# Gated cross-attention and LoRA-FFN: three of the sixteen softmax products on GpSimd, and the exponentials' rests by head

## The chip, the cores and the metric

The kernel runs on all 8 cores of one Trainium2 chip, each core on two of the sixteen batch entries, with nothing passed between cores. The time is the device time of the slowest core, in microseconds (us). Each core has TensorE (PE, matmuls), VectorE (DVE), ScalarE (ACT), GpSimd (POOL) and SyncE (SP, which here issues every DMA).

## The reference

For each of the 16 batch entries (256 rows of 256 numbers, a context of 256 rows):

```python
x = x + tanh(g_xattn) * xattn(layernorm(x), ctx)     # 16 heads of 64
#   sim  = clip(where(mask, q k^T * 64**-0.5, -max), -5, 5)
#   out  = softmax(sim) v ;  xattn = out @ Wo + bo
x = x + tanh(g_ffn) * ffn(layernorm(x))
#   top1 = argmax(x @ gate_W^T + gate_b)             # 8 experts
#   inter = relu(x @ wi_W^T + wi_b + lora[top1](x)) ;  ffn = inter @ wo_W^T + wo_b
```

## The kernel before

Every float32 matrix is split into two parts that TensorE multiplies at full pace: a rounded part `hi`, and the rest `lo = value - hi`. A product of two matrices is three products of parts: hi by hi, and each hi by the other's lo. So each operand costs a rounding copy (mostly on ScalarE) and a subtraction (VectorE or GpSimd).

The work of a core is cut into steps named by what they do, by the batch entry b (0 or 1) and by a number k. Each engine has its own hand-ordered list of steps (`TENSOR_ORDER`, `SCALAR_ORDER`, `VECTOR_ORDER`, `GPSIMD_ORDER`, `SYNC_ORDER`) and goes through it in that order; between engines only semaphores wait. On TensorE they are:

- `fill` and 11 warm-up matmuls: matmuls of a unit matrix that nothing reads.
- `xT`, `x2T`: transpositions of normalised rows. `q`, `k`, `v`: projections in four pieces of 512 columns.
- `scores b.k`: one pair of heads, k = 0 to 7, into the two-bank-pair tile `s_ps[k % 2]`.
- `apply b.k`: probabilities of the pair times `v`, into `o_ps[k % 2]`, in three thirds (hi by hi, `v_lo`, `probs_lo`) of eight matmuls. `v` has columns of ones, so half of the output rows are the sums of the exponentials (the denominators).
- `wo` (output projection), `gate`, `downT`, `up`, `add_lora`, `y`: the second half of the layer.

For a pair k the chain is: `clip` (VectorE, L920, `s_ps` to `exp_s`), `probs` on ScalarE (L537 rounded exponentials, `exp_hi`; L538 full ones, `exp_done`), `probs` on GpSimd (L498, the rests of both heads, 1024 columns in one instruction, `probs2_lo`), `apply` (L668), `den` (ScalarE, L544 and L545, the denominators to `o_raw`), `norm` (VectorE, `norm_o`: two transpositions around a reciprocal, then L832 and L833 multiply the two heads' outputs from PSUM by the inverses), and for two pairs together `o` (rounding on ScalarE into `oT_hi`, rest on GpSimd or VectorE into `oT_lo`). `apply k` waits for `exp_hi k`, and for `o_normed` of pair k - 2, because it overwrites that pair's `o_ps`. `clip k` waits for `apply k - 2`, as `exp_s` has two slots.

The projections and the second half share two PSUM banks, `g_ps`, in turn: a step waits until VectorE has made the rest from the step before in its bank (`FREES`). `choose` on VectorE picks the expert from `gate` and writes what `downT` transposes. `hi:NAME` and `lo:NAME` are the rounding and the rest of a piece of a weight. `x_rstd` and `x2_rstd` (GpSimd, L461) stand between the statistics and the normalising of a batch entry's rows. If `VECTOR_ORDER` has a `probs b.k`, VectorE makes the rest of that pair's first head; before, it has none.

Of the kernel before, what the change touches and what calls it, by code (L numbers as in the profile page):

```python
# [24 lines left out]

SCALAR_ORDER = (
# [1029 lines left out]
```

## Time and profile before

| | us |
|---|---|
| median of 3 runs | 131.5 (131.48 to 131.6) |
| profiled execution | 131.79 |
| its span on the slowest core (first to last instruction) | 129.8 (the page gives 129.7) |
| spans of the other cores | 129.0 to 129.7 |
| TensorE busy | 122.2 |
| VectorE, ScalarE, GpSimd busy | 96.6, 84.5, 77.0 |

Times inside the trace are counted from the first instruction. In the timeline and in the chain, a line with "xN" is N instructions of one kind in a row. The timeline's second number runs to the end of the last of them; matmuls overlap, so the distance between two starts tells TensorE's pace better than the lengths do.

### The profile page before, as it was taken

Reading aid. Unit: us, or ns where it says so; the run is one execution under the profiler, and the core shown is the slowest. Engines: PE = TensorE matmul, PEld = TensorE weight load, DVE = VectorE, ACT = ScalarE, POOL = GpSimd, SP = SyncE. Lnnn points to the kernel's source line nnn. Section 1 sums busy time; section 2 is a strip of 40 time slices with the busy share of each in tenths; the row PEclk is TensorE's granted clock in tenths of the full one; section 3 lists DMA queues with packets and bytes.
Section 4 is the critical chain, followed back from the end, with each engine's and each line's share of the span. In section 5 each row is a group of like instructions: output and inputs, shape, how many; then the busy total and the mean of one; then the engine's idle time right before and its main releaser. Section 6 shows DMA issues by size and latency. Waiting matters only on the chain.

```text
span 129.7 us, 2695 instructions; the slowest of 8 cores (129.0 to 129.8 us)
## 1 busy us (share of the span) xinstructions
PE 122.2 (94%) x1014; PEld 114.5 (88%) x1014; DVE 96.6 (75%) x209; ACT 84.5 (65%) x133; POOL 77.0 (59%) x64
## 2 busy tenths in 40 slices
PE   5997999999999999999999998989998998999991
PEld 5997787999999799898999997979988998999990
DVE  0239869989878999899999989999888285261711
ACT  3328679979899999989968849879955300103400
POOL 4320196994998689970999883947999604100000
PEclk9999999999999999999999999999999999999999
DMA  3799999303540000001601200000000000101011
GB/s 110 182 301 287 296 255 308 140 24 143 179 147 3 5 0 0 0 0 18 230 0 14 72 0 3 0 5 0 3 0 5 0 0 0 40 0 46 0 40 40
DMA packets 4332, 9.39 MB, mean 72 GB/s; under 512 B 608, under 2 KB 1120, under 8 KB 4320
## 3 DMA queue, kind: packets, MB, share of 16 engines
q1 hardware_dynamic: 4320, 9.22, 23.4%
q8 instruction: 8, 0.13, 0.5%
q14 instruction: 4, 0.03, 0.1%
HBM read 8.70 MB, written 0.52 MB: 71 GB/s over the span
## 4 chain that ended last, share of the span: by engine, by line
PE 71%; DVE 11%; POOL 6%; DMA 5%; issue 3%; ACT 2%; SPq 1%; ACTq 0%; DVEq 0%; POOLq 0%
PE o_ps L668 13%; PE g_ps L685 9%; PE s_ps L647 8%; PE g_ps L714 8%; PE g_ps L700 8%; PE g_ps L786 7%; PE s_ps L729 5%; DMA x_in<-in_x 5%; PE g_ps L729 4%; PE s_ps L766 4%; POOL probs_lo_part L498 4%; PE g_ps L614 1%; DVE exp_s L920 1%; PE g_ps L766 1%; POOL rstd L461 1%
## 5 line engine op out<-in xcount | busy, mean ns | idle before, releaser
L498 POOL TENSOR_TENSOR probs_lo_part<-exp_s,probs_hi_part 128x1024 fp32r<-128x1024 f32 x16 | 38.6, 2410 | 12.0 <-ACT exp_s L538 11.9
L920 DVE SCALAR_TENSOR_TENSOR exp_s<-s_ps,bound 128x1024 f32<-128x1024 f32 x16 | 19.5, 1218 | 0.9 <-PE s_ps L647 0.5
L537 ACT ACTIVATE probs_hi_part<-exp_s 128x1024 fp32r<-128x1024 f32 x16 | 16.9, 1057 | 0.6 <-DVE exp_s L920 0.3
L538 ACT ACTIVATE exp_s<-exp_s 128x1024 f32<-128x1024 f32 x16 | 16.7, 1045 | 0.0
L668 PE MATMUL o_ps<-probs_lo_part,v_hi 128*128 128x256 f32 x64 | 10.5, 286 | 0.3 <-POOL probs_lo_part L498 0.3
L668 PE MATMUL o_ps<-probs_hi_part,v_hi 128*128 128x256 f32 x64 | 10.6, 288 | 0.0
L668 PE MATMUL o_ps<-probs_hi_part,v_lo 128*128 128x256 f32 x64 | 10.3, 283 | 0.0
L474 POOL TENSOR_TENSOR oT_lo<-o_raw,oT_hi 128x512 fp32r<-128x512 f32 x6 | 7.8, 1304 | 3.6 <-ACT oT_hi L522 3.6
L544 ACT ACTIVATE o_raw<-o_ps 64x256 f32<-64x256 f32 x16 | 6.1, 382 | 5.3 <-PE o_ps L668 4.8
L668 PEld LDWEIGHTS o_ps<-probs_lo_part,v_hi 128*128 128x128 f32 x64 | 8.8, 191 | 0.7 <-POOL probs_lo_part L498 0.7
L668 PEld LDWEIGHTS o_ps<-probs_hi_part,v_hi 128*128 128x128 f32 x64 | 8.8, 189 | 0.5
L668 PEld LDWEIGHTS o_ps<-probs_hi_part,v_lo 128*128 128x128 f32 x64 | 8.8, 190 | 0.0
L786 PE MATMUL g_ps<-wf_hi,inter_hi 128*128 128x256 f32 x32 | 7.9, 285 | 0.0
L786 PE MATMUL g_ps<-wf_lo,inter_hi 128*128 128x256 f32 x32 | 7.8, 283 | 0.0
L825 DVE STREAM_TRANSPOSE den_T<-o_raw 128x256 f32<-128x256 f32 x16 | 7.0, 439 | 0.8 <-ACT o_raw L545 0.7
L522 ACT ACTIVATE xT_hi<-g_ps 128x512 fp32r<-128x512 f32 x3 | 1.8, 594 | 8.9 <-PE g_ps L614 8.9
L829 DVE STREAM_TRANSPOSE o_raw<-den_inv 128x256 f32<-128x256 f32 x16 | 7.1, 446 | 0.6
L647 PE MATMUL s_ps<-qT_hi,kT_hi 64*128 64x256 f32 x64 | 7.5, 311 | 0.0
L522 ACT ACTIVATE kT_hi<-g_ps 128x512 fp32r<-128x512 f32 x8 | 4.8, 595 | 4.1 <-PE g_ps L700 4.0
L832 DVE TENSOR_TENSOR o_raw<-o_ps,o_raw 64x256 f32<-64x256 f32 x16 | 6.7, 416 | 0.5
L833 DVE TENSOR_TENSOR o_raw<-o_ps,o_raw 64x256 f32<-64x256 f32 x16 | 6.8, 428 | 0.2
L461 POOL TENSOR_TENSOR rstd<-var_eps,neg_half 128x2 f32<-128x2 f32 x4 | 2.8, 698 | 7.0 <-DVE var_eps L808 7.0
(167 smaller groups left out, 353.5 us busy)
## 6 DMA issues: line engine op xcount, KB each, us to landing
w_buf<-in_Wk SPq DMA_DIRECT2D x4, 256.0 KB, 7.0
w_buf<-in_Wq SPq DMA_DIRECT2D x4, 256.0 KB, 7.6
w_buf<-in_Wv SPq DMA_DIRECT2D x2, 512.0 KB, 8.7
w_buf<-in_Wo SPq DMA_DIRECT2D x2, 512.0 KB, 7.9
w_buf<-in_woT SPq DMA_DIRECT2D x2, 512.0 KB, 3.5
w_buf<-in_wiT SPq DMA_DIRECT2D x2, 512.0 KB, 4.2
x_in<-in_x SPq DMA_DIRECT2D x3, 256.0 KB, 4.7
c_in<-in_ctxT SPq DMA_DIRECT2D x2, 256.0 KB, 5.9
```

Source lines behind the costliest of these rows:

```text
L474: pool.tensor_tensor(oT[1][:, 2 * k:2 * k + 2, :], o_raw[:, s:s + 2, :], as_f32(oT[0][:, 2 * k:2 * k + 2, :]), ALU.subtract).then_inc(o_lo ...
L498: pool.tensor_tensor(lo, exp_s[:, k % 2, heads, :, :], as_f32(hi), ALU.subtract) \
L537: act.activation(probs[0][:, k % 2, :, :, :], c, ACT.Exp, scale=SCALE).then_inc(exp_hi, 1)
L538: act.activation(c, c, ACT.Exp, scale=SCALE).then_inc(exp_done, 1)
L647: last = pe.matmul(s_ps[a][:, h, j, :], kT[kp][rows, slot, a, keys], qT[qp][rows, slot, a, :], start=j == 0 and n == 0, stop=j == JC - 1 a ...
L668: last = pe.matmul(o_ps[k % 2][:, h, :], v[vp][:, j, k, h:h + 2, :].rearrange("k a d -> k (a d)"), probs[pp][:, k % 2, h, j, :], start=n = ...
L685: last = pe.matmul(ps[:, T * a:T * a + T], wq[wp][:, c, cols], xT[xp][:, c, :], start=n == a == c == 0, stop=n == 2 and a == 1 and c == KC ...
L700: last = pe.matmul(ps[:, M * a:M * a + M], wk[wp][:, c, cols], cT[xp][:, c, :], start=n == a == c == 0, stop=n == 2 and a == 1 and c == KC ...
L714: last = pe.matmul(ps[:, :], cT[xp][:, c, 128 * j:128 * j + 128], wv[wp][:, c, HALF * half:HALF * half + HALF], start=n == c == 0, stop=n ...
L729: last = pe.matmul(ps[:, 0:D], oT[op][:, c, 128 * k:128 * k + 128], wo[wp][:, c, :], start=n == c == wp == 0, stop=n == 1 and c == NP - 1)
L786: last = pe.matmul(ps[:, 0:D], inter[ip][:, f, 128 * k:128 * k + 128], wf[wp][:, f, :], start=n == f == wp == 0, stop=n == 1 and f == FC - 1)
L920: last = dve.scalar_tensor_tensor(exp_s[:, k % 2, :, :, :].rearrange("p h j t -> p (h j) t"), s_ps[k % 2][:, :, :, :].rearrange("p h j t - ...
```

## The change

1. *Rests by head.* GpSimd makes the rests of a pair in two instructions of 512 columns, one for each head, and `apply` waits for each head's rest ahead of that head's four matmuls, not for both ahead of the third.
2. *Products on GpSimd.* For the pairs 0.2, 1.2 and 1.6 VectorE stops after the inverses are spread. ScalarE copies the pair's outputs from `o_ps` to a new tile `sums`, in two more instructions of its `den` step, and GpSimd multiplies (`mul`). The next `apply` in that bank waits for the copy (`sums_copied`). `o_normed` becomes one semaphore for each pair number, and ScalarE's `o` waits for both of its pairs.
3. *The five orders* are written anew. Moved between engines: `hi:wk 0.0` and `hi:gate 0.0` from ScalarE to GpSimd, `lo:wq 0.3` and both `o 0.2` and `o 1.2` (rests) from VectorE to GpSimd, `lo:wo 0.1` from GpSimd to VectorE, the first head's rest of pair 1.7 from GpSimd to VectorE. One `fill` is dropped.

```diff
 TENSOR_ORDER = (
-    "fill 0.219, fill 0.221, k 0.0, fill 0.223, fill 0.208, fill 0.222, xT 0.0, k 0.1, q 0.0, v 0.0, scores 0.0, "
-    "v 0.1, q 0.1, scores 0.1, v 0.2, q 0.2, apply 0.0, scores 0.2, scores 0.3, k 0.2, v 0.3, apply 0.1, k 0.3, "
+    "fill 0.343, k 0.0, fill 0.348, fill 0.345, fill 0.347, xT 0.0, k 0.1, q 0.0, v 0.0, scores 0.0, v 0.1, "
+    "scores 0.1, q 0.1, v 0.2, scores 0.2, scores 0.3, q 0.2, apply 0.0, k 0.2, v 0.3, apply 0.1, k 0.3, q 0.3, "
+    "scores 0.4, scores 0.5, xT 1.0, apply 0.2, k 1.0, apply 0.3, q 1.0, v 1.0, scores 0.6, scores 0.7, "
+    "apply 0.4, q 1.1, apply 0.5, k 1.1, v 1.1, scores 1.0, scores 1.1, apply 0.6, q 1.2, apply 0.7, v 1.2, "
...
-    "k 1.2, scores 1.2, scores 1.3, k 1.3, apply 1.0, q 1.3, apply 1.1, wo 0.0, wo 0.1, apply 1.2, scores 1.4, "
-    "apply 1.3, x2T 0.0, scores 1.5, v 1.3, gate 0.0, scores 1.6, scores 1.7, apply 1.4, downT 0.0, up 0.0, "
-    "apply 1.5, add_lora 0.0, up 0.1, apply 1.6, add_lora 0.1, up 0.2, apply 1.7, add_lora 0.2, up 0.3, "
-    "add_lora 0.3, wo 1.0, wo 1.1, y 0.0, x2T 1.0, y 0.1, gate 1.0, up 1.0, up 1.1, downT 1.0, up 1.2, "
+    "k 1.2, scores 1.2, scores 1.3, k 1.3, q 1.3, apply 1.0, apply 1.1, wo 0.0, wo 0.1, apply 1.2, scores 1.4, "
+    "scores 1.5, apply 1.3, x2T 0.0, v 1.3, scores 1.6, gate 0.0, scores 1.7, apply 1.4, downT 0.0, up 0.0, "
+    "apply 1.5, add_lora 0.0, up 0.1, add_lora 0.1, apply 1.6, up 0.2, apply 1.7, add_lora 0.2, up 0.3, wo 1.0, "
+    "wo 1.1, add_lora 0.3, y 0.0, x2T 1.0, y 0.1, gate 1.0, up 1.0, up 1.1, downT 1.0, up 1.2, add_lora 1.0, "
...
 VECTOR_ORDER = (
+    "q 0.0, bounds 0.0, lo:wv 0.1, v 0.0, clip 0.0, v 0.1, clip 0.1, q 0.1, x_stats 1.0, x_stats 1.1, lo:wo 0.0, "
+    "v 0.2, q 0.2, clip 0.2, norm 0.0, k 0.2, v 0.3, x_norm 1.0, clip 0.3, k 0.3, norm 0.1, q 0.3, clip 0.4, "
+    "xT 1.0, lo:wo 0.1, k 1.0, biases 0.0, clip 0.5, norm 0.2, q 1.0, norm 0.3, clip 0.6, v 1.0, q 1.1, "
+    "clip 0.7, lo:lora 0.1, norm 0.4, k 1.1, norm 0.5, v 1.1, clip 1.0, q 1.2, clip 1.1, lo:lora 0.0, v 1.2, "
+    "norm 0.6, k 1.2, norm 0.7, k 1.3, clip 1.2, q 1.3, clip 1.3, norm 1.0, norm 1.1, x2 0.0, x2 0.1, "
+    "x2_stats 0.0, x2_stats 0.1, clip 1.4, x2_norm 0.0, norm 1.2, clip 1.5, x2T 0.0, norm 1.3, v 1.3, "
+    "choose 0.0, clip 1.6, norm 1.4, clip 1.7, up 0.0, norm 1.5, probs 1.7, up 0.1, norm 1.6, norm 1.7, x2 1.0, "
+    "up 0.2, x2_stats 1.0, x2 1.1, x2_stats 1.1, up 0.3, x2_norm 1.0, y 0.0, x2T 1.0, y 0.1, choose 1.0, up 1.0, "
...
 GPSIMD_ORDER = (
+    "hi:wk 0.0, lo:wk 0.0, x_rstd 0.0, lo:wq 0.1, hi:gate 0.0, lo:wq 0.2, ones 0.0, probs 0.0, lo:gate 0.0, "
+    "lo:wk 0.2, probs 0.1, x_rstd 1.0, lo:wk 0.3, lo:wq 0.3, ctx 1.0, probs 0.2, probs 0.3, probs 0.4, o 0.0, "
+    "mul 0.2, probs 0.5, lo:wf 0.0, probs 0.6, o 0.1, probs 0.7, lo:wi 0.0, probs 1.0, probs 1.1, residual 0.0, "
+    "o 0.2, o 0.3, lo:wi 0.1, probs 1.2, probs 1.3, x2_rstd 0.0, x2_bias 0.0, o 1.0, mul 1.2, probs 1.4, "
+    "probs 1.5, o 1.1, probs 1.6, probs 1.7, lo:wf 0.1, mul 1.6, o 1.2, o 1.3, residual 1.0, x2_rstd 1.0, "
...
                 elif what == "mul":
+                    wait(pool, inv_spread, b, k)
+                    wait_sums(pool, b, k)
+                    pool.tensor_tensor(o_raw[:, k % 4, :], sums[:, k % 2, :], o_raw[:, k % 4, :], ALU.mult) \
+                        .then_inc(o_normed[k], 1)
...
                     wait(pool, exp_done, b, k)
-                    heads = slice(1, 2) if (b, k) in VECTOR_PROBS else slice(0, 2)
-                    hi, lo = [part[:, k % 2, heads, :, :] for part in probs]
-                    pool.tensor_tensor(lo, exp_s[:, k % 2, heads, :, :], as_f32(hi), ALU.subtract) \
-                        .then_inc(probs2_lo, 1)
+                    for h in range(2):
+                        if h == 0 and (b, k) in VECTOR_PROBS:
+                            continue
+                        hi, lo = [part[:, k % 2, h, :, :] for part in probs]
+                        pool.tensor_tensor(lo, exp_s[:, k % 2, h, :, :], as_f32(hi), ALU.subtract) \
+                            .then_inc(probs2_lo, 2 if (b, k) in VECTOR_PROBS else 1)
...
+                    if (b, k) in GPSIMD_PRODUCTS:
+                        wait(act, o_normed, b, k - 2)
+                        act.activation(sums[0:64, k % 2, :], o_ps[k % 2][0:64, 0, :], ACT.Copy)
+                        act.activation(sums[64:128, k % 2, :], o_ps[k % 2][64:128, 1, :], ACT.Copy) \
+                            .then_inc(sums_copied[k], 1)
...
-                        if pp == LO:
-                            if (b, k) in VECTOR_PROBS:
-                                pe.wait_ge(probs_lo, VECTOR_PROBS.index((b, k)) + 1)
-                            wait(pe, probs2_lo, b, k)
                         for h in range(2):
+                            if pp == LO:
+                                if (b, k) in VECTOR_PROBS and h == 0:
+                                    pe.wait_ge(probs_lo, VECTOR_PROBS.index((b, k)) + 1)
+                                else:
+                                    wait(pe, probs2_lo, b, 2 * k + h)
```

SyncE's list now loads `wv 0.1`, `gate`, `wq 0.1`, `wq 0.2`, `wo 0.0`, the first half of lora and `wq 0.3` ahead of `x 1.0`, which waits for `xT 0.0`; before, `gate`, `wq 0.3`, `wo 0.0` and lora stood behind it.

## Rows read from the trace of the kernel before

**Rows 1.** The page's first part: busy us, share of the span, instructions.
```profile
PE 122.2 (94%) x1014; PEld 114.5 (88%) x1014; DVE 96.6 (75%) x209; ACT 84.5 (65%) x133; POOL 77.0 (59%) x64
```

**Rows 2.** Windows of five stretches: length, busy us of each engine, granted clock, DMA.
```profile
10.68:49.94 39.26, 39.26 (x326) 35.33 (x327) 34.85 (x63) 34.69 (x55) 28.90 (x20) 1.00 0.49 141
49.94:74.92 24.98, 24.98 (x218) 23.76 (x217) 23.80 (x46) 22.12 (x35) 20.33 (x11) 1.00 0.17 43
74.92:87.98 13.06, 11.81 (x109) 10.46 (x107) 12.24 (x37) 9.89 (x15) 8.64 (x6) 1.00 0.00 1
87.98:109.69 21.71, 20.70 (x166) 19.93 (x167) 16.14 (x38) 10.58 (x19) 14.76 (x10) 1.00 0.01 2
109.69:127.59 17.90, 17.38 (x146) 17.18 (x146) 6.80 (x20) 3.16 (x6) 1.03 (x1) 1.00 0.07 23
```

**Rows 3.** Timeline of TensorE: start, length, line, names, count, idle before.
```profile
48.72 0.64 PE L668 MATMUL o_ps<-probs_hi_part,v_lo 128*128 128x256 f32 x4
49.36 0.74 PE L668 MATMUL o_ps<-probs_lo_part,v_hi 128*128 128x256 f32 x4
...
78.40 0.64 PE L668 MATMUL o_ps<-probs_lo_part,v_hi 128*128 128x256 f32 x4
79.47 0.63 PE L614 MATMUL g_ps<-ident,x2n 128*128 128x128 f32 x4 [0.43 <-DVE x2n L813]
...
86.52 0.64 PE L668 MATMUL o_ps<-probs_lo_part,v_hi 128*128 128x256 f32 x4
87.98 0.41 PE L751 MATMUL g_ps<-ident,down_s 128*128 128x128 f32 x2 [0.82 <-DVE down_s L795]
...
96.28 0.64 PE L668 MATMUL o_ps<-probs_hi_part,v_lo 128*128 128x256 f32 x4
97.16 0.74 PE L668 MATMUL o_ps<-probs_lo_part,v_hi 128*128 128x256 f32 x4 [0.25 <-POOL probs_lo_part L498]
97.74 0.39 PE L774 MATMUL g_ps<-downT,lora_w 128*128 128x256 f32 x2
98.48 0.74 PE L766 MATMUL g_ps<-x2T_hi,wi_hi 128*128 128x256 f32 x4 [0.35 <-DVE inter_lo L983]
...
100.24 0.28 PE L729 MATMUL s_ps<-wo_hi,oT_hi 128*128 128x256 f32 x1
```

**Rows 4.** The page's groups: count, busy us, mean ns of one.
```profile
L498 POOL TENSOR_TENSOR probs_lo_part<-exp_s,probs_hi_part 128x1024 fp32r<-128x1024 f32 x16 | 38.6, 2410 | 12.0 <-ACT exp_s L538 11.9
L474 POOL TENSOR_TENSOR oT_lo<-o_raw,oT_hi 128x512 fp32r<-128x512 f32 x6 | 7.8, 1304 | 3.6 <-ACT oT_hi L522 3.6
L544 ACT ACTIVATE o_raw<-o_ps 64x256 f32<-64x256 f32 x16 | 6.1, 382 | 5.3 <-PE o_ps L668 4.8
L832 DVE TENSOR_TENSOR o_raw<-o_ps,o_raw 64x256 f32<-64x256 f32 x16 | 6.7, 416 | 0.5
```

**Rows 5.** Timeline of the first 12 us, ScalarE and GpSimd.
```profile
4.59 0.61 ACT L522 ACTIVATE wk_hi<-w_buf 128x512 fp32r<-128x512 f32 x1
...
9.15 0.70 POOL L461 TENSOR_TENSOR rstd<-var_eps,neg_half 128x2 f32<-128x2 f32 x1 [2.59 <-DVE var_eps L808]
```

**Rows 6.** Timeline from 23 us, VectorE and GpSimd.
```profile
23.51 1.31 DVE L795 TENSOR_TENSOR wo_lo<-w_buf,wo_hi 128x1024 fp32r<-128x1024 f32 x1
23.70 2.27 POOL L468 TENSOR_TENSOR wk_lo<-w_buf,wk_hi 128x512 fp32r<-128x512 f32 x1
```

**Rows 7.** Timeline of VectorE from 78 to 88 us, first and last of 24 lines.
```profile
78.60 0.73 DVE L813 TENSOR_SCALAR x2n<-x,moments,rstd 128x256 f32<-128x256 f32 x2
...
87.61 0.22 DVE L795 TENSOR_TENSOR down_s<-x2n,down_s 128x64 fp32r<-128x64 f32 x1
```

**Rows 8.** Timeline from 100 us, ScalarE and GpSimd, the last pairs.
```profile
100.89 0.64 ACT L522 ACTIVATE oT_hi<-o_raw 128x512 fp32r<-128x512 f32 x1 [1.04 <-DVE o_raw L833]
...
101.67 1.30 POOL L474 TENSOR_TENSOR oT_lo<-o_raw,oT_hi 128x512 fp32r<-128x512 f32 x1 [1.15 <-ACT oT_hi L522]
```

**Rows 9.** The chain that ended last, in order of time, from 100.40 us.
```profile
100.40 6.01 PE s_ps L729 x48
```

More of the change, by code:

```diff
@@ L101, in gated_cross_attention_and_lora_ffn @@
     VECTOR_PROBS = [(b, p) for what, b, p in VECTOR if what == "probs"]
+    GPSIMD_PRODUCTS = [(b, p) for what, b, p in GPSIMD if what == "mul"]
     with ExitStack() as ctx:
@@ L166, in gated_cross_attention_and_lora_ffn @@
         o_raw = sb("o_raw", [128, 4, T])
+        sums = sb("sums", [128, 2, T])
         x2 = [sb("x2", [128, IT, D]), x_in]
@@ L245, in gated_cross_attention_and_lora_ffn @@
         inv_spread = event("inv_spread", NP)
-        o_normed = event("o_normed", NP)
+        o_normed = events("o_normed", NP)
+        sums_copied = events("sums_copied", NP)
         x2_ready = event("x2_ready", IT)
@@ L258, in gated_cross_attention_and_lora_ffn @@
         ctx_lo = event("ctx_lo", 1)
-        probs2_lo = event("probs2_lo", NP)
+        probs2_lo = event("probs2_lo", 2 * NP)
         rstd_ready = event("rstd_ready", 1)
@@ L294, in wait, with wait_sums @@
                 eng.wait_ge(sem, value)
+        def wait_sums(eng, b, k):
+            eng.wait_ge(sums_copied[k], sum((n, k) in GPSIMD_PRODUCTS for n in range(b + 1)))
         def as_f32(ap):
@@ L468, in _ @@
                     pool.tensor_tensor(w[1], buf, as_f32(w[0]), ALU.subtract).then_inc(split[name][k], 1)
+                elif what == "mul":
+                    wait(pool, inv_spread, b, k)
+                    wait_sums(pool, b, k)
+                    pool.tensor_tensor(o_raw[:, k % 4, :], sums[:, k % 2, :], o_raw[:, k % 4, :], ALU.mult) \
+                        .then_inc(o_normed[k], 1)
                 elif what == "o":
@@ L552, in _ @@
                         wait_split(act, "wo")
+                    wait(act, o_normed, b, 2 * k)
                     wait(act, o_normed, b, 2 * k + 1)
@@ L653, in _ @@
                     wait(pe, exp_hi, b, k)
-                    wait(pe, o_normed, b, k - 2)
+                    pair_before = divmod(b * NP + k - 2, NP)
+                    if pair_before in GPSIMD_PRODUCTS:
+                        wait_sums(pe, *pair_before)
+                    else:
+                        wait(pe, o_normed, *pair_before)
                     wait(pe, v_hi, b, 1 + 2 * (k // (NP // 2)))
@@ L661, in _ @@
                                 wait(pe, v_lo, b, j + 2 * (k // (NP // 2)))
-                        if pp == LO:
-                            if (b, k) in VECTOR_PROBS:
-                                pe.wait_ge(probs_lo, VECTOR_PROBS.index((b, k)) + 1)
-                            wait(pe, probs2_lo, b, k)
                         for h in range(2):
+                            if pp == LO:
+                                if (b, k) in VECTOR_PROBS and h == 0:
+                                    pe.wait_ge(probs_lo, VECTOR_PROBS.index((b, k)) + 1)
+                                else:
+                                    wait(pe, probs2_lo, b, 2 * k + h)
                             for j in range(JC):
@@ L826, in norm_o @@
                 wait(dve, den_turned, b, p)
+                wait(dve, inv_spread, b, p - 1)
                 dve.reciprocal(den_inv[:, :], den_T[:, 0:T:32]).then_inc(inverted, 1)
@@ L830, in norm_o @@
                               den_inv[:, :, None].to_broadcast([128, T // 32, 32])).then_inc(inv_spread, 1)
+                if (b, p) in GPSIMD_PRODUCTS:
+                    return
                 wait(dve, inv_spread, b, p)
@@ L833, in norm_o @@
                 dve.tensor_tensor(o_raw[64:128, slot, :], o_ps[p % 2][64:128, 1, :], o_raw[64:128, slot, :],
-                                  ALU.mult).then_inc(o_normed, 1)
+                                  ALU.mult).then_inc(o_normed[p], 1)
             def choose(b, ps):
```

44 rows, old and new, of tables (GPSIMD_ORDER, SCALAR_ORDER, SYNC_ORDER, TENSOR_ORDER) are left out of this document.

## The prediction

> **What bounds the kernel now.** I read three views. First the busy shares: TensorE is the only engine that is nearly always at work, 122.2 of 129.7 us [rows 1]. Then the same by stretch, cut at five instructions of TensorE: the first transposition of x at 10.68, `k 1.1` at 49.94, `apply 1.2` at 74.92, `downT 0.0` at 87.98, `x2T 1.0` at 109.69. TensorE is busy all 39.26 and all 24.98 us of the first two, lacks 1.25 of 13.06 us in the third, 1.0 of 21.71 in the fourth and 0.5 of 17.90 in the last [rows 2]. The granted clock is 1.00 in all five. No matmul is added or removed after 10.68, so this change can only move the time through TensorE's waits.
>
> Third, the places in TensorE's timeline. A group of four matmuls that follows without a wait starts 0.48 after the one before it, and one of two 0.24 after. The last third of `apply 0.5` at 49.36 comes 0.64 after the group before it, so 0.16 late, and its successor about 0.10 more. `x2T 0.0` at 79.47 is 0.59 late, for VectorE's normalised rows; `downT 0.0` at 87.98 is 0.98 late, for `choose`; the last third of `apply 1.7` is 0.40 late, for GpSimd's rest, and `up 0.3` at 98.48 is 0.50 late, for VectorE's `inter_lo` [rows 3]. That is 2.7 us which an order of work could give back.
>
> **The parts and their prices.** *Halves.* A rest (`probs_lo`) of 1024 columns takes 2.41 us on GpSimd, a two-input instruction of 512 columns 1.30 [rows 4]. Two halves are 2.60, the first ready 1.1 us sooner than the whole, the second 0.2 later. `apply` asks for the second half 0.48 later than for the first, so waiting head by head gives up to 0.3 us where GpSimd is the late one. That takes the 0.26 at 49.36 and the 0.40 at `apply 1.7`. It adds 0.2 x 15 = 3.0 us to GpSimd, less 1.1 for the one pair whose first half goes to VectorE.
>
> *Three products.* VectorE loses two instructions of 0.42 each with their gaps, 0.90 us each time, at pairs 0.2, 1.2 and 1.6. ScalarE gains two copies of 0.38, 0.78 us each time. GpSimd gains a product of 256 columns that the trace does not have. From above it is at most the 512-column 1.30; from below a quarter of the 1024-column 2.41, 0.6. I take 0.7, nearer the low end, since the line through 512 and 1024 columns leaves 0.2 fixed [rows 4]. The bank of `o_ps` is freed by ScalarE's copy instead of by VectorE's product, which is earlier; no `apply` waits on it now.
>
> *The start.* GpSimd, not ScalarE, rounds the first piece of `wk`. Its copy of 512 columns is not in the trace: not under nothing, and not over twice the two-input 1.30 (the output is the same). ScalarE began the same piece at 4.59, so it had landed. From there GpSimd is done 2.6 later and with the rest at 8.5, ahead of `rstd` at 9.15 [rows 5], which sets `xT` at 10.68 through VectorE. One `fill` fewer lies in time that waits for x. I cost the start at nothing. If `rstd` were pushed back the time would grow one for one. SyncE's queue issues x 1.0 later and gate, wq and wo earlier, so it no longer stands behind the wait for `xT`; the pieces arrive before ScalarE's queue comes to them.
>
> *First two stretches, 10.68 to 74.92.* I walked the five orders with the durations of before. Without interference TensorE reaches `apply 1.2` 0.3 us earlier, by 0.26 at 49.36 and a little in the transitions. But the walk leaves slacks of only 0.1 to 0.3: at `k 0.3`, `v 1.0`, `apply 0.5`, `apply 0.6` (which needs the norm of 0.4) and `apply 0.7`. VectorE now makes `lo:wo 0.1` (it was GpSimd's) and makes `lo:wo 0.0` and `lo:lora 0.1` beside GpSimd work. What that costs the trace shows once: GpSimd's `wk_lo` began at 23.70, beside VectorE's `wo_lo` of 23.51 to 24.82, and took 2.27 instead of 1.30. It did its 1.15 us after the other had ended [rows 6]. In the walk `lo:wo 0.0` meets the rest of pair 0.0 (0.5 us late at `k 0.3`), `lo:wo 0.1` meets that of 0.3 (0.4 late at `v 1.0`), `lo:lora 0.1` meets `lo:wf 0.0` (0.7 late at `apply 0.6`). GpSimd's own longer queue makes `apply 0.5` and `apply 0.7` 0.1 and 0.15 late. The full bill is 1.85. A stall at one place gives time to the next, so I take 1.0, with 0 and 1.85 as the ends.
>
> The Trainium skill, in "SBUF — State Buffer", section "Who interferes with whom", has a rule that speaks against this change: a VectorE instruction with two inputs in SBUF and a GpSimd instruction that reads SBUF exclude each other for the whole instruction. The trace agrees, with the 2.27 us above. By that rule the halves help VectorE in, and it then holds up the second half.
>
> *Third stretch.* VectorE works without a gap from `x2_norm` at 78.60 to the end of `choose`, 87.61 + 0.22 [rows 7], and `downT` waits for that. Its list is the same after the change but for the product of pair 1.2: 0.90 less. TensorE's own work from `x2T` to `downT` is 6.5 us and has 0.9 to spare, `x2T` itself now stands behind both `scores 1.5` and `apply 1.3` and does not wait. ScalarE's 0.78 for the sums goes before `probs 1.4` and `x2T`; the latter is needed by `gate` 1.4 us later than it is then ready. I take 0.75.
>
> *Fourth stretch.* From `downT` to the first `wo 1.0` matmul at 100.24 were 12.26 us [rows 3]; without the late 0.40 and 0.50 and with `add_lora 0.3` (0.24) behind `wo 1.1`, 11.1; the walk says 10.9. Then what is late next is the last pair itself. From the end of `apply 1.7`, where the next group starts at 97.74, to the end of `oT_hi` at 101.53 were 3.79 us, and to that of `oT_lo` at 102.97, 5.23 [rows 3, 8]. `wo 1.0` now asks for that pair 0.24 + 1.40 + 1.43 = 3.07 after `apply 1.7`, so it stalls 0.7, and 0.24 again for `oT_lo`. From 100.24 to `x2T 1.0` were 9.45 us; the chain has the two `wo` in 6.17 of them, 0.4 more than 48 starts 0.12 apart [rows 9]. With 0.94 of stall in place of 0.4 it is 10.0. 10.9 + 10.0 = 20.9 against 21.71: 0.8 gained. *Last stretch*: `y 0.1` before `choose 1.0` on VectorE takes a product out of its way and nothing waits for it; 0.
>
> **Sum.** -0.3 + 1.0 - 0.75 - 0.8 = -0.85 us. The profiled execution took 131.79 us with a span of 129.8, so 2.0 lie around the span; the median of the runs is 131.50. From that median: 130.65, say 130.6.
>
> **Rivals.** *The clean walk.* The interference falls into idle time, as it did in most places of before, and the first stretches give 0.3 instead of losing 0.7: 131.5 - 0.3 - 0.75 - 0.8 = 129.65. For it: only one instruction of before was held for a microsecond. Against it: five slacks of at most 0.3.
> *Nothing gained.* The full 1.85 is paid: 131.5 - 1.85 + 1.85 = 131.5. The stalls have moved from the end to the middle. For it: GpSimd's load grows by some 6 us, on a queue that `apply` waits for.
> *Slower.* VectorE makes the first half of pair 1.7 from two SBUF inputs at about the time GpSimd ends the other half and turns to `lo:wf 0.1`, 2.4 us. If GpSimd gets in first, VectorE's half is ready 2.1 us after `apply 1.7` asks for it, and the norms 1.6 and 1.7 stand behind it on VectorE: 130.65 + 2.15 = 132.8. It decides when `lo:wf 0.1` starts even 0.1 us before VectorE's half is issued; if VectorE is the first, `lo:wf` has no reader near and the cost is nil.
>
> **How the numbers follow.** Chances: the forecast 0.45 (its own range 130.0 to 131.2), the clean walk 0.20, nothing gained 0.20, slower 0.15. A change of 0.2% (0.26 us) is about what a measurement can tell from none. Faster: 0.45 x 0.95 + 0.20 + 0.04 = 0.67. Same: 0.02 + 0.12 = 0.14. Slower: 0.15 + 0.04 = 0.19. The range runs from the clean walk less its error, 129.3, to 132.2, which leaves out most of the slower case.
>
> **What would show it.** GpSimd's group of rests: 31 instructions of 512 columns at 1.25 to 1.35 us. Three products of 0.55 to 1.3. `xT` at 10.7 still. TensorE's `apply 1.2` at 75.3 to 76 (clean walk: 74.6), from there `downT 0.0` 12.3 later instead of 13.06, `x2T 1.0` 20.9 later instead of 21.71, the end 17.9 later. A two-input VectorE instruction of over 1.3 us at 1024 columns, or over 1.0 at 512, marks a collision; one at pair 1.7 marks the slower case. I would be wrong if the start moves, if a half costs clearly more than 1.3 us, or if a wait for `o_normed` or a `g_ps` bank appears in the first 60 us.

## The result and the profile after

The changed kernel takes 131.11 us in the median of 18 executions (130.48 to 132.56), the one before 131.61 beside it (18 executions). The ratio is 0.9963, with a 95% interval of 0.9946 to 0.998: 0.5 us faster, where 0.9 had been forecast. The ratio leaves out two executions on each side in a slower state (142.8 us for before, 132.5 and 132.56 for after), which the medians include. The second comparison of the same two kernels gave 0.9937 (below), so 0.5 to 0.8 us.

The page of after, its busy shares and the groups that answer to [rows 1] and [rows 4]:

```profile
PE 122.9 (94%) x1010; PEld 115.3 (88%) x1010; DVE 97.8 (75%) x202; ACT 86.0 (66%) x137; POOL 83.5 (64%) x86
...
L515 POOL TENSOR_TENSOR probs_lo_part<-exp_s,probs_hi_part 128x512 fp32r<-128x512 f32 x31 | 39.9, 1314 | 5.9 <-ACT exp_s L555 5.6
...
L561 ACT ACTIVATE o_raw<-o_ps 64x256 f32<-64x256 f32 x16 | 6.1, 382 | 3.1 <-PE o_ps L697 2.6
```

GpSimd has the 31 halves at 1.31 us that were forecast and 6.5 us more work. Its product of 256 columns takes 0.74 (forecast 0.7), the copy of the first piece of `wk` 0.61:

```profile
L481 POOL TENSOR_TENSOR o_raw<-sums,o_raw 128x256 f32<-128x256 f32 x3 | 2.2, 741 | 0.0
```

The page is of core 4, which in this execution (132.17 us) was longer than the seven others for a reason of its own:

```profile
core 3: 129.0 us, clock 0.997
core 4: 130.4 us, clock 0.987
```

So the stretches are read on core 3, the longest of the others. The columns are those of [rows 2]; the cuts are the same five instructions:

```profile
10.40:50.20 39.80, 39.64 (x326) 35.23 (x326) 36.71 (x61) 35.34 (x57) 28.86 (x28) 1.00 0.48 153
50.20:75.38 25.18, 25.18 (x216) 23.86 (x217) 23.69 (x45) 23.26 (x35) 24.31 (x18) 1.00 0.07 22
75.38:87.57 12.19, 11.56 (x109) 10.27 (x107) 11.51 (x35) 9.19 (x16) 8.74 (x9) 1.00 0.00 0
87.57:108.91 21.34, 20.53 (x166) 19.85 (x167) 15.63 (x36) 11.35 (x21) 15.37 (x13) 1.00 0.01 2
108.91:126.80 17.89, 17.41 (x146) 17.20 (x146) 6.94 (x20) 3.16 (x6) 1.03 (x1) 1.00 0.07 23
```

| stretch | before | after | moved | forecast |
|---|---|---|---|---|
| first two | 64.24 | 64.98 | +0.74 | +0.7 |
| third | 13.06 | 12.19 | -0.87 | -0.75 |
| fourth | 21.71 | 21.34 | -0.37 | -0.8 |
| last | 17.90 | 17.89 | 0 | 0 |
| sum | 116.91 | 116.40 | -0.5 | -0.85 |

Taken core by core, the differences agree with these within 0.15 us, core 4's first stretch apart. The sum agrees with the difference of the medians. Of the 0.35 us that it lacks, the fourth stretch lost 0.43, the first two 0.04, and the third gave 0.12 back.

**Where the fourth stretch's gain stayed.** TensorE of after, core 3, the first of the 48 matmuls of `wo 1.0` and `wo 1.1`, and the places where they wait:

```profile
98.59 0.28 PE L758 MATMUL s_ps<-wo_hi,oT_hi 128*128 128x256 f32 x1
...
99.89 0.28 PE L758 MATMUL s_ps<-wo_lo,oT_hi 128*128 128x256 f32 x1
100.79 0.38 PE L758 MATMUL s_ps<-wo_hi,oT_hi 128*128 128x256 f32 x1 [0.62 <-ACT oT_hi L539]
...
101.37 1.37 PE L758 MATMUL s_ps<-wo_hi,oT_lo 128*128 128x256 f32 x8
102.58 0.28 PE L758 MATMUL s_ps<-wo_hi,oT_hi 128*128 128x256 f32 x1
```

`wo 1.0` now starts 11.02 us after `downT 0.0` instead of 12.26, as the walk had it (10.9). But its 24 matmuls last 3.99 us, from 98.59 to 102.58, where 24 starts 0.12 apart are 2.87: it stands still for 1.12 us. The waits are 0.78 ahead of the matmul at 100.79, 0.10 behind it, and 0.24 within the eight that read `oT_lo`. The next fences say why. ScalarE and VectorE of after, what comes between the last `apply` and `oT_hi`:

```profile
97.14 0.38 ACT L561 ACTIVATE o_raw<-o_ps 64x256 f32<-64x256 f32 x1 [0.81 <-PE o_ps L697]
...
100.11 0.63 ACT L539 ACTIVATE oT_hi<-o_raw 128x512 fp32r<-128x512 f32 x1 [1.06 <-DVE o_raw L865]
```
```profile
97.96 0.42 DVE L854 STREAM_TRANSPOSE den_T<-o_raw 128x256 f32<-128x256 f32 x1
...
99.14 0.42 DVE L864 TENSOR_TENSOR o_raw<-o_ps,o_raw 64x256 f32<-64x256 f32 x1
99.56 0.43 DVE L865 TENSOR_TENSOR o_raw<-o_ps,o_raw 64x256 f32<-64x256 f32 x1
```

From the start of the group behind `apply 1.7` (96.94) to the end of `oT_hi` (100.74) are 3.80 us, against 3.79 before [rows 3, 8]: the chain of the last pair is as long as it was. Of the 1.24 us that TensorE gained ahead of `wo 1.0` it spends 0.87 more than before waiting for that chain.

**Where the first stretches lost time.** VectorE of after, core 3, the two instructions that scale the bias rows (`biases 0.0`) and the `clip` behind them; then GpSimd:

```profile
41.90 0.35 DVE L936 TENSOR_SCALAR rows_in<-rows_in,tgate 128x256 f32<-128x256 f32 x1
42.16 1.40 DVE L937 TENSOR_SCALAR rows_in<-rows_in,tgate 128x256 f32<-128x256 f32 x1
43.48 1.21 DVE L952 SCALAR_TENSOR_TENSOR exp_s<-s_ps,bound 128x1024 f32<-128x1024 f32 x1
```
```profile
42.12 2.60 POOL L515 TENSOR_TENSOR probs_lo_part<-exp_s,probs_hi_part 128x512 fp32r<-128x512 f32 x2 [2.11 <-ACT exp_s L555]
```

The second instruction is the same as the first and takes 1.40 instead of 0.35. GpSimd had begun a rest 0.04 us ahead of it. It waits for that half to end, and `clip 0.5` starts 1.05 late. `scores 0.7`, which needs it, waits on TensorE: from the start of `scores 0.6` to that of `scores 0.7` are 1.11 us instead of 0.82, and `scores 0.7` itself lasts 0.91 instead of 0.80. That is 0.40 of the 0.54 us of the first stretch. VectorE's later steps come late too. The rest of `v 1.0` on VectorE, and `k 1.1` on TensorE, which needs the bank that it frees:

```profile
49.47 0.68 DVE L824 TENSOR_TENSOR v_lo<-g_ps,v_hi 128x512 fp32r<-128x512 f32 x1
```
```profile
50.20 0.74 PE L729 MATMUL g_ps<-cT_hi,wk_hi 128*128 128x256 f32 x4
```

`k 1.1` starts 0.17 late and then lasts 0.10 longer, and the unit `apply 0.7` is 0.15 longer. All of this, 0.82 us together, is gone in the run below that moves the two bias instructions. So this one collision costs a little more than the two stretches lost (0.74); the other differences are pieces of about 0.1, gains and losses.

VectorE was held at more places in these stretches: 1.02 us instead of 0.17 at 23.37 and 1.54 instead of 0.73 at 31.56 (the statistics and the normalising of x, `tensor_scalar` instructions with one tile as input), 1.46 instead of 1.22 at 24.30 and 1.10 instead of 0.74 at 60.77. No unit of TensorE near them is longer by more than 0.11. In the kernel before, its only such place is the first bias instruction, 0.62 instead of 0.35 at 40.80.

### The profile page after: what moved, and what is told of

It reads as the page before. It is cut to its first block, busy times and chain, and to the rows that moved or that the text cites. A ratio compares the mean times of both kernels' runs of the same rounds, so it can differ in the third digit from the quotient of the medians.

```text
span 130.4 us, 2729 instructions; the slowest of 8 cores (128.0 to 130.4 us)
## 1 busy us (share of the span) xinstructions
PE 122.9 (94%) x1010; PEld 115.3 (88%) x1010; DVE 97.8 (75%) x202; ACT 86.0 (66%) x137; POOL 83.5 (64%) x86
## 4 chain that ended last, share of the span: by engine, by line
PE 66%; DVE 16%; ACT 5%; DMA 5%; issue 4%; POOL 1%; SPq 1%; DVEq 0%; ACTq 0%
PE o_ps L697 13%; PE g_ps L714 8%; PE g_ps L729 8%; PE s_ps L671 7%; PE g_ps L815 7%; PE g_ps L743 7%; DMA x_in<-in_x 5%; PE g_ps L758 4%; PE s_ps L795 4%; PE s_ps L758 4%; DVE exp_s L952 2%; PE g_ps L638 1%; DVE o_raw L859 1%; DVE den_T L854 1%; POOL rstd L470 1%
## 5 line engine op out<-in xcount | busy, mean ns | idle before, releaser
L515 POOL TENSOR_TENSOR probs_lo_part<-exp_s,probs_hi_part 128x512 fp32r<-128x512 f32 x31 | 39.9, 1314 | 5.9 <-ACT exp_s L555 5.6
L488 POOL TENSOR_TENSOR oT_lo<-o_raw,oT_hi 128x512 fp32r<-128x512 f32 x8 | 10.4, 1305 | 0.5 <-ACT oT_hi L539 0.4
L477 POOL TENSOR_TENSOR wq_lo<-w_buf,wq_hi 128x512 fp32r<-128x512 f32 x3 | 3.9, 1306 | 8.7 <-ACT wq_hi L539 8.7
L671 PEld LDWEIGHTS s_ps<-qT_hi,kT_hi 64*128 64x128 f32 x64 | 4.8, 185 | 3.0 <-issue 1.8
L539 ACT ACTIVATE oT_hi<-o_raw 128x512 fp32r<-128x512 f32 x8 | 5.0, 626 | 2.7 <-DVE o_raw L865 2.6
```

The costliest lines, as they stand in the source:

```text
L488: pool.tensor_tensor(oT[1][:, 2 * k:2 * k + 2, :], o_raw[:, s:s + 2, :], as_f32(oT[0][:, 2 * k:2 * k + 2, :]), ALU.subtract).then_inc(o_lo ...
L515: pool.tensor_tensor(lo, exp_s[:, k % 2, h, :, :], as_f32(hi), ALU.subtract) \
L539: act.activation(out_, in_, func).then_inc(done, 1)
L671: last = pe.matmul(s_ps[a][:, h, j, :], kT[kp][rows, slot, a, keys], qT[qp][rows, slot, a, :], start=j == 0 and n == 0, stop=j == JC - 1 a ...
```

## The experiments

All kernels but the ones that take the last pairs last compute the same sums in the same order; those add the same products in another order.

**The same comparison again.** No edit.

> The changed kernel once more, as the yardstick of this call: about 0.5 us under the kernel before (ratio 0.996). Theory START (the dropped fill lets TensorE stand idle for over a microsecond before the first transposition on a core whose x lands late, and its granted clock then falls): some executions have one core at a mean clock under 0.99 whose span is 1.5 us longer than the median core's. Theory TAIL (the clock has no part; the forecast was only missed in the fourth stretch): no such core.

Measured: 130.77 us (130.59 to 131.32, 7 executions), before 131.50; the ratio to before is 0.9937, with a 95% interval of [0.9915, 0.9959], and the results below are given in the same way. The stretches are those above, on all eight cores (64.95 to 65.02, 12.18 to 12.20, 21.35 to 21.37), core 4 now too. Core 4's longer first stretch belonged to one execution. The median of the slowest core gained 0.73 us here, more than the stretches' 0.5. The mean span of a core over all executions gained 0.54 (129.10 before, 128.56 after), so the stretches account for the cores' gain; why the slowest core gained more was not separated.

**One `fill` more ahead of `xT 0.0`.**

```diff
-    "fill 0.343, k 0.0, fill 0.348, fill 0.345, fill 0.347, xT 0.0, ...
+    "fill 0.343, k 0.0, fill 0.348, fill 0.345, fill 0.347, fill 0.349, xT 0.0, ...
```

> The changed kernel with one fill more (five, as before), all else the same. START: no core under a mean clock of 0.99 in any execution, the long executions are gone, the median 0.1 to 0.3 us lower than the changed kernel's. TAIL: the same median as the changed kernel within 0.15 us and the same spread.

Measured: 130.86 (130.71 to 130.95, 6); 0.9936 [0.9915, 0.9958]. The same as after. The dropped `fill` neither cost nor gave anything in the median.

**The three products back on VectorE**, all queues else as after (`mul` 0.2, 1.2 and 1.6 taken out of GpSimd's list, so ScalarE's copies go too).

> The changed kernel with the three products back on VectorE (no copies to the sums, no GpSimd products), the same orders otherwise. If the products are what lets choose end earlier: the way from apply 1.2 to downT grows from 12.2 to about 13.0 us, the time by 0.6 to 0.9 us over the changed kernel's. If the gain of that stretch is the reordering alone: within 0.2 us of the changed kernel.

Measured: 136.25 (135.07 to 137.04, 6); 1.0339 [1.0291, 1.0388], far more than either expectation. VectorE, then TensorE, core 3:

```profile
41.63 1.46 DVE L904 TENSOR_SCALAR rows_in<-rows_in,tgate 128x256 f32<-128x256 f32 x1
43.01 1.38 DVE L905 TENSOR_SCALAR rows_in<-rows_in,tgate 128x256 f32<-128x256 f32 x1
```
```profile
45.57 0.50 PE L639 MATMUL s_ps<-qT_hi,kT_hi 64*128 64x256 f32 x4 [1.24 <-DVE exp_s L920]
...
47.58 0.71 PE L665 MATMUL o_ps<-probs_hi_part,v_hi 128*128 128x256 f32 x4 [1.03 <-ACT probs_hi_part L522]
```

Both bias instructions now meet a GpSimd half, and `scores 0.7` and `apply 0.4` wait over a microsecond each; the first stretch takes 41.97. The mean granted clock also fell to 0.987 or less on six cores, mostly in the third stretch. So the later stretches are read on cores 1 and 5, where it stayed at 1.000: third 13.07 (the 12.19 of after plus 0.88), fourth 22.3 (0.9 more, all of it between the first `wo 1.0` and `x2T 1.0`). The four stretches are 3.8 us longer on these cores, and on the slowest core the clock comes on top. What follows: the orders of after are made for these products, and without them the loss is 5 us, though the three products are 2.7 us of VectorE. The third stretch's gain is theirs, as the forecast had it.

**Whole rests in the new orders** (GpSimd makes both heads in one instruction; `apply` waits once).

```diff
-                    for h in range(2):
-                        if h == 0 and (b, k) in VECTOR_PROBS:
-                            continue
-                        hi, lo = [part[:, k % 2, h, :, :] for part in probs]
-                        ...
-                            .then_inc(probs2_lo, 2 if (b, k) in VECTOR_PROBS else 1)
+                    heads = slice(1, 2) if (b, k) in VECTOR_PROBS else slice(0, 2)
+                    hi, lo = [part[:, k % 2, heads, :, :] for part in probs]
+                        ...
+                        .then_inc(probs2_lo, 2)
...
-                                    wait(pe, probs2_lo, b, 2 * k + h)
+                                    wait(pe, probs2_lo, b, 2 * k + 1)
```

> The changed kernel with the rests of a pair in one GpSimd instruction of 1024 columns again and one wait for it; the first half of pair 1.7 stays on VectorE. If the halves matter: applies 0.3, 0.5, 0.7 and 1.6 wait 0.2 to 0.5 us each for the rests, and the time is 0.5 to 1.2 us longer than the changed kernel's. If they don't: within 0.2 us, or shorter, since GpSimd has 3 us less to do.

Measured: 132.42 (131.75 to 133.97, 12); 1.0061 [1.0031, 1.0091], 1.65 us over the changed kernel. The loss is larger than expected and lies elsewhere. The cores fall into two kinds, seven and one. Core 0 (span 130.0), VectorE and GpSimd:

```profile
41.87 2.56 DVE L903 TENSOR_SCALAR rows_in<-rows_in,tgate 128x256 f32<-128x256 f32 x1
```
```profile
41.88 2.39 POOL L481 TENSOR_TENSOR probs_lo_part<-exp_s,probs_hi_part 128x1024 fp32r<-128x1024 f32 x1 [2.36 <-ACT exp_s L521]
```

Core 2 (span 128.1), the same two:

```profile
41.99 0.35 DVE L903 TENSOR_SCALAR rows_in<-rows_in,tgate 128x256 f32<-128x256 f32 x1
```
```profile
42.02 2.61 POOL L481 TENSOR_TENSOR probs_lo_part<-exp_s,probs_hi_part 128x1024 fp32r<-128x1024 f32 x1 [2.36 <-ACT exp_s L521]
```

Either VectorE is held and its 0.35 becomes 2.56, or GpSimd is held and its 2.39 becomes 2.61. The recorded starts don't tell which: VectorE's comes 0.002 to 0.022 us ahead of GpSimd's on all eight cores, by 0.022 on core 2 and by the same on core 1, where VectorE was held. On core 2 the first two stretches are 64.36, on core 0 66.35; the third and fourth are those of after on both (12.19 and 21.40; 12.18 and 21.41). So in the second half of the kernel the halves give nothing, and in the first their worth in these orders is that a collision with a rest costs 1.05 us instead of 2.2. The core where VectorE was not held is 0.6 us better than after, since it pays nothing for the collision; that isn't a worth of whole rests.

**`biases 0.0` moved ahead** in VectorE's list, right behind `xT 1.0`.

```diff
-    "xT 1.0, lo:wo 0.1, k 1.0, biases 0.0, clip 0.5, norm 0.2, ...
+    "xT 1.0, biases 0.0, lo:wo 0.1, k 1.0, clip 0.5, norm 0.2, ...
```

> The changed kernel with VectorE's biases step moved from behind k 1.0 to behind xT 1.0, where GpSimd is idle for 2 us. In the changed kernel its second instruction takes 1.40 us instead of 0.35, since GpSimd's rests of pair 0.4 had begun 0.04 us earlier, and clip 0.5 and scores 0.7 are late behind it. If that collision is what the first stretch lost: the way from xT to k 1.1 falls from 39.80 to 39.2 to 39.4 us and the time by 0.4 to 0.6 us. If, as forecast, lo:wo 0.0, lo:wo 0.1 and lo:lora 0.1 cost the stretch its time: under 0.15 us.

Measured: 130.67 (130.27 to 130.84, 6); 0.9916 [0.9893, 0.994]. VectorE, then TensorE:

```profile
39.98 0.35 DVE L904 TENSOR_SCALAR rows_in<-rows_in,tgate 128x256 f32<-128x256 f32 x1
40.24 0.35 DVE L905 TENSOR_SCALAR rows_in<-rows_in,tgate 128x256 f32<-128x256 f32 x1
```
```profile
42.38 0.73 PE L711 MATMUL g_ps<-wv_hi,cT_hi 128*128 128x512 f32 x2 [0.43 <-DVE kT_lo L792]
```

Both run in 0.35, and the 0.82 us at `scores 0.7`, `k 1.1` and `apply 0.7` are gone. But `k 1.0`'s rest now stands behind two more instructions, and `v 1.0`, which waits for its bank, comes 0.56 later. So the first two stretches take 64.71 instead of 64.98. The way from `xT` to `k 1.1` is 39.79, as before the edit, where 39.2 to 39.4 had been expected: there the new wait takes all that the old one gives, and the 0.27 us come behind it. The time fell by 0.1 (130.67 against 130.77) to 0.3 us (by the ratios), less than the 0.4 to 0.6 expected.

**The last pair's chunks last.** `wo 1.0` and `wo 1.1` first add the heads of pairs 0 to 5 for both row halves and then those of the last two pairs; `up 0.2` goes ahead of `x2 1.0` on VectorE. (A "chunk" `c` is one pair's share of the sum.)

```diff
+                    late = NP - 2 if b == B - 1 else 0
...
+                    if late and k == 0:
+                        wait_bank(pe, "wo", b, 1)
+                        for i in range(2):
+                            wo_part(i, range(late), True, False)
+                    wo_part(k, range(late, NP), not late, True).then_inc(wo_mm, 1)
```

> The changed kernel with wo 1.0 and wo 1.1 summing the chunks of the last two head pairs behind all others of both (same products, another order of addition), and up 0.2 ahead of x2 1.0 on VectorE. If the wait for the last pair is what kept the fourth stretch at 21.4 us instead of 20.9: TensorE's wait of 0.8 at oT_hi is gone, downT to x2T 1.0 falls to 20.2 to 20.6, the time by 0.8 to 1.1 us. If VectorE's way from wo 1.1 to the normalised rows is the bound and not TensorE: under 0.3.

Measured: 130.51 (129.73 to 131.76, 8); 0.9905 [0.9873, 0.9937]. From `wo 1.0` to `x2T 1.0` 9.48 us instead of 10.32, and fourth stretch 20.51 to 20.55 on the cores. TensorE, the first of the 48 matmuls of `wo` and the group behind them:

```profile
97.64 0.28 PE L728 MATMUL s_ps<-wo_hi,oT_hi 128*128 128x256 f32 x1
...
103.54 0.40 PE L780 MATMUL g_ps<-downT,lora_w 128*128 128x256 f32 x2
```

The 48 take 5.90 us without a stall, against 6.87 in after (98.59 to 105.46). Of these 0.97 us 0.13 are lost again, as VectorE has both halves of `x2 1.0` and their statistics to do at nearly the same time. The move of `up 0.2` alone can't be the gain: in after VectorE waited 0.90 us for TensorE behind it. The mean span of a core over all executions falls from 128.6 to 127.75. That is the time that the wait for the last pair had taken: 0.8 us, twice the forecast's miss of 0.4. The median of the slowest core fell by only 0.3 us (130.51 against 130.77), less than expected; two of the eight executions had a core at a mean clock of 0.987, and without them it is 130.39. The rest of that difference wasn't separated.

**`add_lora 0.3` back ahead of `wo 1.0`.**

```diff
-    ... up 0.3, wo 1.0, wo 1.1, add_lora 0.3, y 0.0, ...
+    ... up 0.3, add_lora 0.3, wo 1.0, wo 1.1, y 0.0, ...
```

> The changed kernel with add_lora 0.3 ahead of wo 1.0 again, as before the change. The forecast counted its move as 0.24 us gained. Rival: wo 1.0 stalls for the last pair anyway, and the 0.24 falls into that stall: the time is the changed kernel's within 0.1 us. If the forecast's count holds: 0.24 longer.

Measured: 130.93 (130.52 to 131.10, 7); 0.9938 [0.9915, 0.996]. `wo 1.0` starts 0.26 us later (11.30 against 11.04 after `downT`) and `x2T 1.0` comes after 21.34 to 21.48 us, against 21.34 to 21.41 in after. The first matmul of `x2T 1.0` in after, and in this run:

```profile
108.91 0.63 PE L638 MATMUL g_ps<-ident,c_in 128*128 128x128 f32 x4 [0.20 <-DVE c_in L842]
```
```profile
108.13 0.63 PE L606 MATMUL g_ps<-ident,c_in 128*128 128x128 f32 x4 [0.41 <-DVE c_in L810]
```

Ahead of `wo 1.0` the two matmuls run while the last pair's chain is on its way; behind `wo 1.1` they run in the wait for the normalised rows, which is 0.20 with them and 0.41 without. They cost nothing in either place, so the move saves nothing.

**`biases` ahead, last pair last, one `fill` more.**

> The changed kernel with biases early, the last pair last and one fill more. If the two are independent: 1.2 to 1.6 us under the changed kernel, 129.2 to 129.7 us. If the second takes up what the first gives: 0.8 to 1.1 under.

Measured: 129.68 (129.62 to 130.49, 6); 0.9854 [0.9826, 0.9881], 1.9 us below the kernel before and better than both. First two stretches 64.4 to 64.7, third 12.19, fourth 20.52. The cores' spans are 127.0 to 127.9 us, against 129.0 to 129.8 of the kernel before. Against after it is 1.1 us (130.77 beside before in the second comparison), between the two expectations, and the sum of what the two edits gave by themselves in the stretches (0.27 and 0.84).

**The halves alone, in the orders of before.** The kernel before with two instructions a pair and a wait for each head.

```diff
+                    for h in range(2):
+                        hi, lo = [part[:, k % 2, h, :, :] for part in probs]
...
                         for h in range(2):
+                            if pp == LO:
+                                wait(pe, probs2_lo, b, 2 * k + h)
```

> Every queue of before, only the rests made and waited for head by head (32 halves, no VectorE half, no product on GpSimd). Theory (halves are worth little by themselves): the 0.26 us at 49.36 and up to 0.3 of the 0.40 at apply 1.7 go, while GpSimd gets 0.2 us more work for each pair; 131.1 to 131.6, no more than 0.4 below before. First rival (the halves are the whole gain, the orders and products give nothing): as after, about 131.0, with downT 0.0 to x2T 1.0 0.4 shorter and apply 1.2 to downT 0.0 0.9 shorter. Second rival (the longer GpSimd load without the orders that allow for it costs more than the halves save): 132 or more, with TensorE late at applies 0.3 to 0.7. In every case apply 1.2 to downT 0.0 should stay at 13.06, since the product of pair 1.2 is still VectorE's.

Measured: 131.66 (131.33 to 131.98, 12); 0.9987 [0.9972, 1.0003], so no difference. GpSimd, then TensorE from `apply 1.7`, core 3:

```profile
94.16 2.53 POOL L467 TENSOR_TENSOR probs_lo_part<-exp_s,probs_hi_part 128x512 fp32r<-128x512 f32 x2
```
```profile
96.14 0.40 PE L635 MATMUL o_ps<-probs_lo_part,v_hi 128*128 128x256 f32 x2
96.75 0.51 PE L635 MATMUL o_ps<-probs_lo_part,v_hi 128*128 128x256 f32 x2 [0.21 <-POOL probs_lo_part L467]
97.10 0.39 PE L741 MATMUL g_ps<-downT,lora_w 128*128 128x256 f32 x2
97.92 0.74 PE L733 MATMUL g_ps<-x2T_hi,wi_hi 128*128 128x256 f32 x4 [0.43 <-DVE inter_lo L950]
```

The first head's two matmuls start at once; the wait for the second remains. From 96.14 to the next unit are 0.96 us where 0.48 would do, so 0.48 late, against 0.50 in before (96.28 to 97.74 where 0.96 would do). The next unit, `up 0.3`, waits for VectorE's `inter_lo` as before. The stretches are 64.2, 13.06, 21.77. The rows show why so little is gained. A third of `apply` is four matmuls (0.48 us), two for each head, and not eight and four as was assumed. So the second head's rest is asked for only 0.24 after the first, and as two halves it is ready 0.2 later than the whole: 0.05 us at the best, by this count.

**The last pair last, in the orders of before.** Same edit of `wo` as above, nothing moved on VectorE.

> Before, but wo 1.0 and wo 1.1 add the chunks of the last two pairs last (same products, another order of addition; nothing else is moved). In the kernel after, this gave 0.8 us between wo 1.0 and x2T 1.0. Theory (in before wo 1.0 starts late enough, behind waits at apply 1.7 and up 0.3, that it stalls for only 0.25 us): a gain of 0.25 at most, 131.25 to 131.5. Rival (taking the last pair last is worth its 0.8 in either kernel, so the change's own part of it is small): 130.7, with wo 1.0 to x2T 1.0 at 8.7 instead of 9.45.

Measured: 132.70 (132.08 to 133.15, 7); 1.0066 [1.0043, 1.0088]: both expectations missed. VectorE and TensorE:

```profile
105.51 0.48 DVE L946 SCALAR_TENSOR_TENSOR x_in<-s_ps,tgate,x_in 128x256 f32<-128x256 f32 x1 [3.96 <-PE s_ps L700]
105.91 1.28 DVE L961 SCALAR_TENSOR_TENSOR inter_lo<-g_ps,inter_hi 128x512 fp32r<-128x512 f32 x2
```
```profile
110.68 0.63 PE L583 MATMUL g_ps<-ident,c_in 128*128 128x128 f32 x4 [0.89 <-DVE c_in L791]
```

`x2 1.0` waits for a `wo 1.0` that now ends 1.4 us later, because both halves' early chunks stand before it. Two rests of `up`, 1.28 us, are queued behind that waiting instruction, ahead of the statistics that `x2T 1.0` needs.

**The same with `up 0.2` and `up 0.3` ahead of `x2 1.0`.**

```diff
-    ... o 1.2, x2 1.0, up 0.2, up 0.3, x2_stats 1.0, ...
+    ... o 1.2, up 0.2, up 0.3, x2 1.0, x2_stats 1.0, ...
```

> The kernel before with the last two pairs' chunks added last, as in the run that took 132.7, and on VectorE up 0.2 and up 0.3 ahead of x2 1.0, into the 3.96 us in which VectorE waited for wo 1.0. The 132.7 came from VectorE: x2 1.0 waits for a wo 1.0 that now ends 1.4 us later (105.51 instead of 104.13), and two rests of up, 1.28 us, stand between it and the statistics, so x2T 1.0 came 4.65 us after the end of wo 1.1 instead of 3.46. Theory (before's wo 1.0 stalls for 0.25 us only, and the rest of the loss was that queue): x2T 1.0 comes 9.2 to 9.25 us after wo 1.0 instead of 9.45 or 10.40; 131.2 to 131.5, no more than 0.3 below before. Rival (the last pair is worth the 0.8 us in this kernel as well, once VectorE's queue is out of its way): wo 1.0 to x2T 1.0 8.7 us, 130.8. Second rival (the loss was not that queue but the longer wait of x2 1.0 itself): 132 or more.

Measured: 131.42 (131.31 to 132.63, 12); 0.9993 [0.9972, 1.0014].

```profile
101.07 1.29 DVE L961 SCALAR_TENSOR_TENSOR inter_lo<-g_ps,inter_hi 128x512 fp32r<-128x512 f32 x2
104.99 0.48 DVE L946 SCALAR_TENSOR_TENSOR x_in<-s_ps,tgate,x_in 128x256 f32<-128x256 f32 x1 [2.63 <-PE s_ps L700]
```

The 1.2 us are back, and what is left of the edit is 0.11 us (9.34 from `wo 1.0` to `x2T 1.0` against 9.45): the stall of 0.25 is gone, and 0.12 is lost behind `wo 1.1` as in the kernel after. In the kernel before, taking the last pair last is worth a tenth; in the kernel after, eight tenths. The loss to the last pair is a consequence of the change: before, TensorE reached `wo 1.0` so late that the chain had nearly caught up.

**One `fill` fewer in the orders of before.**

```diff
-    "fill 0.219, fill 0.221, k 0.0, ...
+    "fill 0.219, k 0.0, ...
```

> Before with one filling product fewer ahead of the first transposition of x, so that TensorE has over 0.2 us more of idle time there; all else is before's. Theory (on the cores where x comes last TensorE's clock is granted at the low level after an idle time of over 1.5 us, and the kernel then takes some 1.5 us more): in one execution out of ten to five the slowest core is 1 to 1.5 us longer, with a mean granted clock under 0.99 on that core alone, the median within 0.3 us of before. Rival (the clock's fall in the profiled execution of after had nothing to do with the fills): as before in median and spread, no core under 0.99.

Measured: 131.63 (131.14 to 131.85, 12); 0.9987 [0.9973, 1.0001], and no core of the 96 under a mean clock of 0.99. The rival's expectation, not the theory's. TensorE's idle time ahead of `xT 0.0` was 1.05 us at most in the profiled execution, so it never came to the 1.69 that core 4 of after had; the run shows that dropping a fill is harmless here, and not what 1.7 us of idle time would do.

## Why the forecast was off in size

*The view* held. TensorE's waits set the time, the five stretches add up, and the difference of their sums (-0.5) is the difference of the medians beside each other.

*Fourth stretch: the step that failed.* It had two halves. The way to `wo 1.0` was forecast at 10.9 and took 11.02. From there to `x2T 1.0` the forecast was 10.0, made as 9.45 with "0.94 of stall in place of 0.4"; measured 10.32. Both stalls were mis-sized. The 0.4 of before was read from the chain's 6.17 us for two units that are 5.76 at 0.12 a start. But the 6.17 run to the end of the last matmul, 0.28 long, and so hold 0.16 that is no stall; the timeline's unit `wo 1.0` lasted 3.12 there against 2.87, so the stall was 0.25. The new one is 1.12 and not 0.94: 0.78 instead of 0.7 for `oT_hi`, 0.24 for `oT_lo` as forecast, and 0.10 behind the first wait, which the forecast left out. 9.45 + 1.12 - 0.25 = 10.32. With the 0.1 on the way, that is the 0.43 missed. Two kernels show that it is this wait: with the last pair taken last in the kernel after, the stretch fell to 20.54, and in the kernel before, where the wait was short, the same edit gave 0.11. The forecast named the right thing that is "late next" and priced it from too coarse a row. `add_lora 0.3` (0.24) was saved on the way, as forecast, but gave nothing in the sum: the run with it put back has a stall that is shorter by as much.

*Third stretch.* -0.75 forecast, -0.87 measured; the product of pair 1.2 leaves VectorE's gapless list. Whole rests left it at 12.19, products put back made it 13.07 where the clock stayed full.

*First two stretches: right sum by luck, wrong reason.* +0.7 forecast, +0.74 measured. Of the three collisions that were named, none made TensorE wait by over 0.1. `lo:wo 0.1` (1.22 at 40.17) and `lo:lora 0.1` (0.74) ran clean; `lo:wo 0.0` took 1.46 at 24.30, and `k 0.3` lasted 1.50 instead of 1.40. The one that counted, 0.82 us, was not on the list, since I looked at VectorE instructions with two inputs only, and the bias rows have one. The stall at 49.36 is gone, as forecast (the last third of `apply 0.5` starts 0.48 after the second). But it went by the new order and not by the halves, since GpSimd had both of them ready at 49.36 and the third starts at 49.55; and 0.17 of its 0.26 came back as `k 1.1`'s wait.

*Halves: mispriced.* Up to 0.3 us was expected at each place where GpSimd is late, from a second head that asks 0.48 after the first. It asks 0.24 after it, which leaves 0.05. By themselves the halves changed nothing measurable (0.9987), and in the new orders they matter by being shorter for VectorE to wait for.

*The start.* At nothing, and the fill put back agrees. `xT 0.0` came at 9.40 to 10.71 over the cores of the profiled execution, at 9.98 to 10.68 in before's.

*The slower rival.* GpSimd and VectorE did meet at pair 1.7, but not in the order that it needed: VectorE's half was issued 0.62 us ahead of `lo:wf 0.1`. GpSimd, then VectorE, core 3:

```profile
94.40 1.30 POOL L515 TENSOR_TENSOR probs_lo_part<-exp_s,probs_hi_part 128x512 fp32r<-128x512 f32 x1 [0.66 <-ACT exp_s L555]
95.65 2.87 POOL L477 TENSOR_TENSOR wf_lo<-w_buf,wf_hi 128x1024 fp32r<-128x1024 f32 x1
```
```profile
95.03 1.22 DVE L824 TENSOR_TENSOR probs_lo_part<-exp_s,probs_hi_part 128x512 fp32r<-128x512 f32 x1
```

VectorE's half was issued while GpSimd made the other, waited for it, and went in ahead of `lo:wf 0.1`, which paid with 2.87 instead of 2.40. It ended at 96.25, and `apply 1.7` asked at 96.46. *Nothing gained* fell by the third stretch, *the clean walk* by the 0.74.

## What to carry to other kernels

When a stretch in front of a waiting unit is shortened, price the wait from the end of the chain it waits for: here the chain was 3.8 us in both kernels, and only what TensorE had left above it could be gained. Read a stall from the starts of the matmuls on both sides of it; a row that runs to the end of the last one holds 0.16 us that is no stall. Look at each short instruction of VectorE that may start near a long one of GpSimd, single-input ones too, and see what stands behind it when you move it: here 0.82 us were freed and 0.56 lost again. A reordering that helps one kernel (last pair last, 0.8 us) can cost another 1.0 us, through what is queued behind an instruction that now waits longer.
